# Counting edges by half groups, ahead of the gathers, in a two-layer graph kernel

## What was changed

Counts and their one-hot matrices are made by halves of a group (two tiles) in place of whole groups. Two halves run in each slot, and in 28 slots (every second one from slot 32 to slot 86) a third, so that the counts run up to 14 groups ahead of the messages. How many matmuls of fillers a slot may take now depends on how many halves it counts: 42 with none, 39 with one, 36 with two, 30 with three. A partial sum may start from 8 products in place of 12. Products of chunks 5 and 6 are held back until all counts are made, and then run in the slots that are left, straight into the chunks' final accumulators. The node steps are reordered: VectorE makes the residual and the rest (`node_res`, `node_rest`) one slot later and earlier within it, the moments later in their slot, the low part a slot later; ScalarE makes the middle part at the end of its slot; a block counts as ready 4 slots after its node slot in place of 3. After the loop chunk 5 comes first.

```diff
--- before.py
+++ after.py
@@ -53,7 +53,7 @@
 
 
 NODE_SLOT = [last_group(q) + 1 for q in range(BLOCKS)]
-READY = 3
+READY = 4
 SLOTS = NODE_SLOT[-1] + READY
 BLOCK_OF_SLOT = {s: q for q, s in enumerate(NODE_SLOT)}
 
@@ -83,27 +83,30 @@
 
 
 FILL = 36
-LEAST = 12
+LEAST = 8
 LATER = 4
-
-
-EXTRA_FROM, EXTRA_EACH, EXTRAS = 8, 4, 0
+ROOM = [FILL + 6, FILL + 3, FILL, FILL - 6]
+
+
+
+EXTRA_FROM, EXTRA_EACH, EXTRAS = 32, 2, 28
 
 
 def counted_in():
 
-    found, at = [], 0
+    halves = [(v, h) for v in range(GROUPS) for h in range(2)]
+    found = []
     for u in range(GROUPS):
-        n = 2 if u >= EXTRA_FROM and (u - EXTRA_FROM) % EXTRA_EACH == 0 and u < EXTRA_FROM + EXTRAS * EXTRA_EACH else 1
-        found.append(list(range(at, min(at + n, GROUPS))))
-        at = min(at + n, GROUPS)
+        extra = EXTRA_FROM <= u < EXTRA_FROM + EXTRAS * EXTRA_EACH and (u - EXTRA_FROM) % EXTRA_EACH == 0
+        found.append(halves[:2 + extra])
+        del halves[:2 + extra]
     return found
 
 
 COUNTED = counted_in()
-COUNT_SLOT = {v: u for u, vs in enumerate(COUNTED) for v in vs}
+COUNT_SLOT = {v: u for u, halves in enumerate(COUNTED) for v, _ in halves}
 HOLD_FROM = COUNT_SLOT[GROUPS - 1] + 1
-HELD = ()
+HELD = (5, 6)
 
 
 def plan():
@@ -113,7 +116,7 @@
     sums, fill = [], [[] for _ in range(GROUPS)]
     now, todo = None, []
     for u in range(GROUPS):
-        room = FILL
+        room = ROOM[len(COUNTED[u])]
         held = sorted(((d, b) for d, b in left if d // ZONES in HELD and u >= HOLD_FROM
                        and NODE_SLOT[b] + READY <= u), key=lambda p: p[::-1])[:room // PARTS]
         fill[u] += [(None, pair) for pair in held]
@@ -727,15 +730,13 @@
                     pe.wait_ge(copied, TILES)
                 node_z(pe, q)
 
-        def node_act_begin(act, u):
-            for q in at_slot(u, 3):
-                node_mid(act, q)
-
         def node_act_relu(act, u):
             for q in at_slot(u, 2):
                 node_turned(act, q)
 
         def node_act_end(act, u):
+            for q in at_slot(u, 3):
+                node_mid(act, q)
             for q in at_slot(u, 2):
                 node_hi(act, q)
             for q in at_slot(u, 1):
@@ -744,17 +745,19 @@
                 node_relu(act, q)
 
         def node_dve_begin(dve, u):
+            for q in at_slot(u, 4):
+                node_lo(dve, q)
+
+        def node_dve_early(dve, u):
             for q in at_slot(u, 3):
-                node_lo(dve, q)
-
-        def node_dve_hots(dve, u):
+                node_rest(dve, q)
+                node_res(dve, q)
+
+        def node_dve_late(dve, u):
             for q in at_slot(u, 1):
                 node_moments(dve, q)
 
         def node_dve_end(dve, u):
-            for q in at_slot(u, 2):
-                node_rest(dve, q)
-                node_res(dve, q)
             for q in at_slot(u, 1):
                 node_norm(dve, q)
 
@@ -901,22 +904,21 @@
                                           start=(j == 0), stop=(j == GROUP - 1))
                 mm.then_inc(p_done, 1)
 
-            def counts(u, of):
-                own = [ob[:, u % 2, j, :] for j in range(GROUP - 1)] + [ob_last[:, u % BUFS, :]]
-                ahead = [ob_last[:, (u - 1) % BUFS, :]] + own[:-1]
-                if of[0] == 0:
-                    pe.wait_ge(ob_done, u + 1)
-                    pe.wait_ge(mvc_done, u + 1)
-                for j in of:
-                    t = u * GROUP + j
+            def counts(v, h):
+                own = [ob[:, v % 2, j, :] for j in range(GROUP - 1)] + [ob_last[:, v % BUFS, :]]
+                ahead = [ob_last[:, (v - 1) % BUFS, :]] + own[:-1]
+                pe.wait_ge(ob_done, 2 * v + h + 1)
+                pe.wait_ge(mvc_done, 2 * v + h + 1)
+                for j in (2 * h, 2 * h + 1):
+                    t = v * GROUP + j
                     if t >= 2:
                         pe.wait_ge(copied, t - 1)
                     pe.wait_ge(mv_done, t + 1)
-                    nc.tensor.matmul(psA[j % 2], own[j], mv[:, u % 2, j, :], start=True, stop=False,
+                    nc.tensor.matmul(psA[j % 2], own[j], mv[:, v % 2, j, :], start=True, stop=False,
                                      skip_group_check=True).then_inc(mv_used, 1)
 
                     nc.tensor.matmul(psA[j % 2].rearrange("p (a w) -> p a w", w=CWIN)[:, :, 0], ahead[j],
-                                     mvc[:, u % 2, j, :], start=False, stop=True, skip_group_check=True)\
+                                     mvc[:, v % 2, j, :], start=False, stop=True, skip_group_check=True)\
                         .then_inc(a_done, 1)
 
             def fill(u):
@@ -936,16 +938,15 @@
 
             features(0)
             for u in range(GROUPS):
-                for v in COUNTED[u][:1]:
-                    counts(v, (0, 1))
+                for v, h in COUNTED[u][:1]:
+                    counts(v, h)
                 if u:
                     sums(u - 1)
-                for v in COUNTED[u][:1]:
-                    counts(v, (2, 3))
+                for v, h in COUNTED[u][1:2]:
+                    counts(v, h)
                 node_pe_counts(pe, u)
-                for v in COUNTED[u][1:]:
-                    counts(v, (0, 1))
-                    counts(v, (2, 3))
+                for v, h in COUNTED[u][2:]:
+                    counts(v, h)
                 if u + 1 < GROUPS:
                     features(u + 1)
                 fill(u)
@@ -967,20 +968,21 @@
                     .then_inc(evicted[s.bank], 1)
 
         def edges_dve(dve):
-            def one_hots(v):
-                k = v % 2
+            def one_hots(v, h):
+                k, tiles = v % 2, range(2 * h, 2 * h + 2)
                 if v >= 2:
-                    dve.wait_ge(a_done, GROUP * (v - 1))
-                for j in range(GROUP):
+                    dve.wait_ge(a_done, GROUP * (v - 1) - 1 + h)
+                for j in tiles:
                     own = ob[:, k, j, :] if j < GROUP - 1 else ob_last[:, v % BUFS, :]
                     t = v * GROUP + j
                     ins = nc.vector.tensor_scalar(own, iota_ps[:, 0:BLOCK], b_key[:, t:t + 1], None, ALU.is_equal)
                 ins.then_inc(ob_done, 1)
-                nc.vector.tensor_tensor(mvc[:, k, :, :],
-                                        iota_ps[:, 0:BLOCKS].unsqueeze(1).to_broadcast([P, GROUP, BLOCKS]),
-                                        c_key[:, v * GROUP:(v + 1) * GROUP].unsqueeze(2)
-                                        .to_broadcast([P, GROUP, BLOCKS]), ALU.is_equal).then_inc(mvc_done, 1)
-                for j in range(GROUP):
+                t = v * GROUP + 2 * h
+                nc.vector.tensor_tensor(mvc[:, k, 2 * h:2 * h + 2, :],
+                                        iota_ps[:, 0:BLOCKS].unsqueeze(1).to_broadcast([P, 2, BLOCKS]),
+                                        c_key[:, t:t + 2].unsqueeze(2).to_broadcast([P, 2, BLOCKS]),
+                                        ALU.is_equal).then_inc(mvc_done, 1)
+                for j in tiles:
                     t = v * GROUP + j
                     if v >= 2:
                         dve.wait_ge(mv_used, t - 2 * GROUP + 1)
@@ -1007,8 +1009,8 @@
                 nc.vector.tensor_tensor(to, psP, to, ALU.add).then_inc(added, 1)
 
             pieces = norms_dve(dve)
-            for v in COUNTED[0]:
-                one_hots(v)
+            for v, h in COUNTED[0]:
+                one_hots(v, h)
             windows(0)
             dve.wait_ge(h_scaled, 1)
             for u in range(GROUPS):
@@ -1026,9 +1028,9 @@
                         nc.vector.tensor_tensor(gathered_tile(u, j), psE[:, j * D:(j + 1) * D], gathered_tile(u, j),
                                                 ALU.add).then_inc(end_sum, 1)
                 if u + 1 < GROUPS:
-                    for v in COUNTED[u + 1][:1]:
-                        one_hots(v)
-                node_dve_hots(dve, u)
+                    for v, h in COUNTED[u + 1][:2]:
+                        one_hots(v, h)
+                node_dve_early(dve, u)
                 if 0 < u < GROUPS - 1:
                     add(u - 1)
                 if u + 1 < GROUPS:
@@ -1037,28 +1039,28 @@
                     (ef_split_lo if u % 2 else ef_split_rest)(dve, u // 2 + 2)
                 if u < len(pieces):
                     pieces[u]()
+                node_dve_late(dve, u)
+                if u + 1 < GROUPS:
+                    for v, h in COUNTED[u + 1][2:]:
+                        one_hots(v, h)
                 evict(dve, u)
                 node_dve_end(dve, u)
-                if u + 1 < GROUPS:
-                    for v in COUNTED[u + 1][1:]:
-                        one_hots(v)
             add(GROUPS - 1)
 
         def edges_act(act):
-            def copy_counts(u, of, base):
-                for j in of:
-                    t = u * GROUP + j
+            def copy_counts(v, h, base):
+                for j in (2 * h, 2 * h + 1):
```

(21 more changed lines are left out.)

## The program it belongs to

```python
# layer 0, then layer norm
e = (edge_feat @ We1 + be1) @ We2 + be2
msg = relu(e + node_feat[src])
pooled = segment_sum(msg, dst, num_segments=3125)
h = (1.0 + eps) * node_feat + pooled
h = relu(bn(h @ Wm1 + bm1)) @ Wm2 + bm2
x = layernorm(x + bn(h))
# layer 1, then layer norm
out1 = einsum('nd,od->no', x, W1) + b1
aggr = segment_sum(x[src], dst, num_segments=3125)
out  = layernorm(x + out1 + einsum('nd,od->no', aggr, W2) + b2)
```

## Where the time went without the edit

| | before |
|---|---|
| time, median of 3 (range) | 572.98 us (572.82 to 574.79) |
| the profiled execution's own time | 573.99 us |
| its span in the trace | 572.2 us |
| mean granted TensorE clock | 0.864 |
| TensorE matmul / weight load busy | 492.5 / 396.0 us |
| VectorE busy | 441.5 us |
| ScalarE busy | 328.2 us |
| GpSimd busy | 395.6 us |

### Profiler output for the unedited kernel

How to read it: one execution, slowest core, us unless ns; L and a number is a source line. 1 busy time by engine, 2 the same in 40 slices (tenths; PEclk the granted TensorE clock), 3 DMA queues, 4 the chain that set the end, 5 groups by cost and what they waited for, 6 DMA issues and landing times.

```text
span 572.2 us, 14423 instructions
## 1 busy us (share of the span) xinstructions
PE 492.5 (86%) x4288; PEld 396.0 (69%) x4288; DVE 441.5 (77%) x1717; ACT 328.2 (57%) x817; POOL 395.6 (69%) x423
## 2 busy tenths in 40 slices
PE   1189999999999798988979998988989998989994
PEld 0056777777778566866766776866867877867894
DVE  4599777868877979787887788788878797887462
ACT  1177657656665666566655666556656556555353
POOL 6777777777777777777777777777777777775000
PEclk9999999975558787789987798869978889889797
DMA  7623333233323233333332333233332333331022
GB/s 237 172 74 83 85 81 91 74 93 87 87 77 91 75 84 92 86 80 88 84 90 74 94 84 82 77 86 83 86 87 75 87 85 82 84 82 46 1 58 58
DMA packets 74336, 48.98 MB, mean 86 GB/s; under 512 B 53474, under 2 KB 67229, under 8 KB 74125
## 3 DMA queue, kind: packets, MB, share of 16 engines
q0 software_dynamic: 13312, 27.23, 17.0%
q1 hardware_dynamic: 60941, 20.77, 14.8%
HBM read 36.12 MB, written 1.60 MB: 66 GB/s over the span
## 4 chain that ended last, share of the span: by engine, by line
POOL 40%; PE 32%; issue 16%; DVE 5%; ACT 3%; DMA 2%; SPq 1%; DVEq 0%; ACTq 0%
POOL work L808 34%; PE ps L843 12%; PE ps L900 7%; POOL AT L808 6%; PE ps L915 5%; PE ps L887 2%; ACT AT L1054 2%; PE ps L604 2%; PE ps L622 1%; PE ps L667 1%; DMA bases<-in_first 1%; DVE work L987 1%; DVE work L977 1%; DVE work L1021 1%; PE ps L918 1%
## 5 line engine op out<-in xcount | busy, mean ns | idle before, releaser
L808 POOL DMA_INDIRECT work<-in_x,idx x336 | 318.5, 948 | 103.6 <-issue 100.9
L1054 ACT CAST AT<-ps 128x350 f32 x416 | 197.0, 473 | 83.3 <-PE ps L918 44.5
L915 PE MATMUL ps<-work 128*128 128x350 f16 x416 | 141.1, 379 | 30.2 <-ACT AT L1054 14.7
L987 DVE TENSOR_SCALAR work<-ps,work 128x350 f16<-128x350 f16 x416 | 136.1, 387 | 1.6 <-issue 1.6
L900 PE MATMUL ps<-work 128*128 128x39 f32 x672 | 111.3, 323 | 5.1 <-issue 4.6
L900 PEld LDWEIGHTS ps<-work 128*128 128x128 f32 x672 | 103.6, 235 | 16.2 <-issue 11.9
L843 PE MATMUL ps<-AT 128*128 128x128 bf16 (+1 forms) x1575 | 113.0, 233 | 0.4 <-DVE AT L695 0.4
L915 PEld LDWEIGHTS ps<-work 128*128 128x128 f16 x416 | 55.3, 133 | 75.5 <-ACT AT L1054 36.4
L843 PEld LDWEIGHTS ps<-AT 128*128 128x128 f16 (+1 forms) x1575 | 104.3, 106 | 0.8 <-DVE AT L695 0.6
L808 POOL DMA_INDIRECT AT<-in_x,idx x80 | 76.0, 950 | 24.4 <-issue 23.5
L977 DVE TENSOR_SCALAR work<-ps,work 128x128 f16<-128x128 f16 x416 | 88.2, 273 | 4.9 <-issue 4.9
(11 more groups left out here) (122 smaller groups left out, 471.4 us busy)
## 6 DMA issues: line engine op xcount, KB each, us to landing
work<-work SPq DMA_DIRECT2D x312, 32.0 KB
work<-in_x,idx POOLq DMA_INDIRECT x336, 2.4
work<-in_efT SPq DMA_DIRECT2D x52, 64.0 KB
hT<-in_xT SPq DMA_DIRECT2D x1, 1600.0 KB, 11.4
xb<-in_x SPq DMA_DIRECT2D x25, 64.0 KB
out<-work SPq DMA_DIRECT2D x6, 256.0 KB
AT<-in_x,idx POOLq DMA_INDIRECT x80
AT<-in_rows SPq DMA_DIRECT2D x1, 512.0 KB, 4.1
```

Source lines behind the costliest of these rows:

```text
L808: pool.indirect_dma_start(gathered_tile(u, j)[0:n, :], None, x, bass.IndirectOffsetOnAxis(idx[0:n, t:t + 1], 0))\
L915: nc.tensor.matmul(psA[j % 2], own[j], mv[:, u % 2, j, :], start=True, stop=False, skip_group_check=True).then_inc(mv_used, 1)
L987: nc.vector.tensor_scalar(mv[:, k, j, :], iota_ps[:, 0:CCOLS], m_key[:, t:t + 1], None, ALU.is_equal).then_inc(mv_done, 1)
L1054: nc.scalar.copy(AT[:, :, bass.ds(base[j], CWIN)], psA[j % 2].rearrange("p (a w) -> p a w", w=CWIN)).then_inc(copied, 1)
```

## On the chip

Run time went up by 6.5%.

| | before | after |
|---|---|---|
| time, median (range) | 572.9 us (572.6 to 574.8) | 610.8 us (608.7 to 612.1) |
| ratio, 95% interval | | 1.065 (1.061 to 1.069) |
| span in the trace | 572.2 us | 609.0 us |
| mean granted TensorE clock | 0.864 | 0.804 |
| TensorE matmul busy | 492.5 us | 509.3 us |

A forecast was written before the change was run, and what follows sets the result against it. The prediction took GpSimd's gathers to bound the edge loop at 5.0 us a group, with TensorE's products as the tail behind it. Its terms, -8 - 2 + 3, gave about 7 us less: 566 us, 80% range 556 to 576.

The forecast's parts named there:

- the gathers bound the loop before: Edge loop: GpSimd gathers back to back, 5.0 us a group; no gather is removed, so only slack changes there.
- 55 to 80 products move ahead, for 8 us: Behind the loop: 55 to 80 of 135 block products move forward, 9 to 13 us off TensorE's tail, counted as 8.
- 2 us fall off the last group: Last group: it loses its one-hots and counts, which stand on the chain, for about 2 us less.
- the extra work stalls GpSimd for 3 us: Slots 32 to 86: every second carries 1.2 us more on VectorE, plus split instructions; 3 us stalls GpSimd.
- the gathers ahead absorb part of the lag: Edge loop: some slots exceed 5.0 us, and the four groups gathered ahead absorb part of the lag.
- the new node order gives VectorE's waits back: Between 300 and 480 us: VectorE waited 14.9 us for gathers, 11.0 for the node's y; new order can return these.
- The way to end slower: Double-filled slots run 0.4 us over GpSimd's pace: 22 us over 56 slots, less 6 absorbed, 10 won; 579 us; slower 0.18.

## Review

### Why the prediction was wrong

The forecast was 566 us, faster; the kernel took 610.8 us, slower by 6.5%. The main cause of the outcome is that the slots of the edge loop no longer fit under the pace of the gathers, 5.0 us a group, so that the last gather starts 49.7 us later. What makes them too long is ScalarE's register loads of the window bases together with the third halves. With the loads of a slot joined into one and the third halves left out, the last gather started at 524.3 us, against 523.5 before, and the kernel took 574.8 us, the time of before.

The loads are shown by themselves: two of them in place of one, put into the kernel before with nothing else, made 573.5 us into 589.7 us, and joining them in the changed kernel took the last gather from 573.2 to 551.1 us and the time from 610.8 to 587.9 us. The remaining 26.8 us of the last gather, 13.1 us of the time, go with the third halves. How much of that is their work on TensorE and VectorE is open, since the joined loads stayed long in the slots around them, up to 1.44 us.

**That the gathers bound the loop before** was right: they ran 1.25 us apart without a stall to 523.5 us. The inference that only slack changes under them held until the slack was gone.

**That 55 to 80 products move ahead, for 8 us, and 2 us fall off the last group** was right in kind, a little small in size (80 products at 0.17 us are nearly 14 us, not 13): 65 products moved (151 left before, 86 after), the last unbroken run of products on the chain shrank from 405 matmuls to 204, and the part behind the last gather from 48.7 to 35.8 us, 12.9 us against the 10 forecast. That is why the span grew by 36.8 us and not by 49.7.

**That the extra work stalls GpSimd for 3 us** is the step that failed; the stalls summed to 50.1 us. One error in it is shown, another argued.

- *A cost was left out.* The sum priced what a third half adds to VectorE, called TensorE "as full", and left out ScalarE, 57% busy. The diff turns one `load_bases` of four values into one call for each half. Such a load is a sequencer instruction, not counted in the busy time, and in the stretch read here ScalarE does nothing else meanwhile. The loads took 0.49 us each for two values, against 0.31 us for one of four, so 1.47 us at the head of a slot with three halves and 0.98 us in the others, where 0.31 us stood. All of it lies between the last work of one slot and the first copy of counts of the next, and TensorE's counts wait for those copies. Two such loads in each slot, put into the kernel before with nothing else, made 573.5 us into 589.7 us. The Trainium skill's "Perfetto Trace Analysis", section "Sequencer Loop", says that a control instruction is executed by the sequencer itself, while work for the engine is queued; the trace agrees, as ScalarE's next copy starts only after the last load, with a hole of 1.47 us.
- *A nearly full loop was taken for one with room.* The prediction saw that VectorE and TensorE were nearly full and still carried 3 us into the sum. Between 205 and 455 us before, TensorE was busy 221.9 of 250.0 us, which leaves 28.1 us. The 28 third halves bring two tiles each, at 0.379 + 0.210 us of matmuls for a tile, which makes 33 us, by these means. The products that share the slots stayed as many (324 in slots 32 to 89 in both plans). But that this overflow stalls GpSimd is argued, not shown. With the loads joined, the third halves kept and GpSimd stalled for 27.5 us, TensorE was busy 236.0 of 275.0 us, about 4.8 us a group at 5.55 us a group, so its busy time alone would have fitted under 5.0 us. The loads are a rival of the same size: in slots 32 to 87 of that kernel three of every four took 0.76, 0.92 or 1.36 us, and all of them 0.84 us on average, 0.53 us more a slot than before, while a group took 0.55 us over the pace. VectorE had a like amount of new work as well. Moving the third halves behind the next group's edge features on TensorE brought the stalls to 19.3 us and the time to 580.2 us, so 8.2 us of the stalls came of their place. The other 19.3 us are open between the loads, TensorE, VectorE and waits between them.

**That the gathers ahead absorb part of the lag** was right, and it hides the damage: the first stall of note is that of group 44 (6.7 us), although every slot from the first had the longer loads. Up to there gathers run eight groups ahead, later four.

**That the new node order gives VectorE's waits back** was right in the crowded loop and worth much more than was said: with the old order put back the changed kernel took 633.1 us, 22.3 us more, and VectorE waited 21.1 us for the node's y in place of 6.4 us. It isn't a gain over the kernel before: with one load a slot and no third halves, the halves and the new order together measured 1.0008 of its time (0.9993 to 1.0023), since there the gathers set the pace.

**The way to end slower** that the prediction named was double-filled slots that run 0.4 us over the pace of the gathers, for 579 us. Slots over the pace of the gathers were what happened, but the size was too small and the register loads were no part of the reason given: between 205 and 502 us a group took 5.95 us, and with one load a slot 5.55 us.

The granted TensorE clock of the profiled execution fell from 0.864 to 0.804 of full speed. It doesn't explain the loss: four executions of the changed kernel were granted 0.80 to 0.85 and took 608.7 to 612.1 us. And between 205 and 455 us the kernel with one load and no third halves was granted 0.79, against 0.86 before, and kept the pace of the gathers. (The prediction gives the clocks of 300 to 480 us before as 0.77 to 0.94; one of the six stretches had 0.99.) The windows of before and of that kernel:

```profile
205.00:455.00 250.00, 221.87 (x2103) 179.94 (x2103) 206.03 (x790) 151.56 (x381) 189.04 (x201) 0.86 0.32 84
```

```profile
205.00:455.00 250.00, 221.09 (x1945) 181.14 (x1945) 203.42 (x809) 144.02 (x363) 189.35 (x200) 0.79 0.34 83
```

### What to carry to other kernels

Before pricing a change by the busy time of the engines, list the instructions that busy time leaves out: register loads, branches, waits. Splitting a loop body multiplies them, and here they lay at the head of ScalarE's slot, in front of copies that TensorE waits for, where 0.67 us more a slot cost 16 us. Join the loads first, and read from the trace how long the joined ones take: here a load of four values took 0.31 or 0.92 us, by the tile it began at. A loop that hides under a pacing engine has slack in each slot, not slack in total: work taken from the end of a kernel is won only if the slots that receive it have room on every engine of their chain, and buffers filled ahead will show a shortage late, far from where it arises.

### What was not expected of the hardware

The length of ScalarE's register load from on-chip memory did not grow simply with the number of values; it went with where the values began as well. All are consecutive values of one row, one for each tile. Medians:

| values | begins at a group's | us | loads |
|---|---|---|---|
| 2 | first or third tile | 0.49 | 208, changed kernel |
| 4 | first tile | 0.31 | 104, kernel before |
| 4 | third tile | 0.92 | 14, changed kernel with one load a slot |
| 6 | first tile | 0.76 | 14, the same |
| 6 | third tile | 1.36 | 14, the same |

On VectorE a load of one value took 0.31 us (x104). So two values cost more than four that begin at a group's first tile, and four that begin two tiles later cost three times as much. Why is open.

The Trainium skill's "DMA: Bandwidth & Descriptors", section "Latency and other measured facts", gives about 600 ns as the floor of a `tensor_load`; the medians of 0.31 and 0.49 us here are below it, and the measurement decides.
